# Score pass, value products, maxima and stack loads of two attention layers regrouped so that heads with shared keys go through TensorE together

**Profile.** How to read it: one execution, slowest core, us unless ns; L and a number is a source line. 1 busy time by engine, 2 the same in 40 slices (tenths; PEclk the granted TensorE clock), 3 DMA queues, 4 the chain that set the end, 5 groups by cost and what they waited for, 6 DMA issues and landing times.

```text
span 987.0 us, 10275 instructions
## 1 busy us (share of the span) xinstructions
PE 542.0 (55%) x3144; PEld 354.6 (36%) x3144; DVE 636.2 (64%) x1880; ACT 254.2 (26%) x664; POOL 520.1 (53%) x520
## 2 busy tenths in 40 slices
...
GB/s 259 74 175 151 139 128 105 151 67 128 90 169 211 96 137 166 141 132 117 115 167 131 135 130 139 155 131 108 152 174 151 120 90 212 124 118 1 59 28 11
DMA packets 48789, 125.49 MB, mean 127 GB/s; under 512 B 11739, under 2 KB 21531, under 8 KB 47678
## 3 DMA queue, kind: packets, MB, share of 16 engines
...
q10 hardware_dynamic: 600, 0.30, 0.1%
...
## 4 chain that ended last, share of the span: by engine, by line
DVE 32%; another core or an unknown queue 20%; PE 16%; issue 14%; DMA 8%; ACT 5%; SPq 2%; POOL 1%; ACTq 0%; DVEq 0%; POOLq 0%
DVE nmax L1185 6%; DVE acc L1177 5%; DVE z L1155 4%; DVE hot L1153 4%; PE experts L785 4%; DMA stackq<-scratchq 4%; DMA rows<-experts_table,idx 2%; PE turn L545 2%; ACT probs L945 2%; PE outs L723 2%; DVE topi L1061 2%; POOL rows L510 1%; ACT diag L999 1%; PE turn L640 1%
## 5 line engine op out<-in xcount | busy, mean ns | idle before, releaser
L510 POOL DMA_INDIRECT rows<-experts_table,idx x512 | 518.9, 1014 | 360.9 <-issue 155.0
L785 PE MATMUL experts<-rows,diag 128*128 128x256 f32 x384 | 140.7, 519 | 97.4 <-ACT diag L999 71.4
L945 ACT ACTIVATE probs<-scores 128x512 f32<-128x512 f32 (+1 forms) x192 | 98.7, 562 | 255.2 <-remote 173.8
L785 PEld LDWEIGHTS experts<-rows,diag 128*128 128x128 f32 x384 | 93.6, 259 | 129.7 <-ACT diag L999 78.9
L1177 DVE SCALAR_TENSOR_TENSOR acc<-rows,zs,acc 128x256 f32<-128x256 f32 x304 | 125.8, 477 | 6.3 <-remote 4.7
L1185 DVE TENSOR_REDUCE nmax<-turn 128x2 f32<-128x512 f32 x128 | 82.6, 683 | 64.7 <-remote 51.2
L640 PE MATMUL turn<-stackk,stackq 72*128 72x256 bf16 x256 | 58.7, 350 | 91.7 <-DVE nmax L1185 56.1
L688 PE MATMUL scores<-stackq,stackk 75*128 75x256 bf16 x256 | 53.1, 328 | 74.5 <-ACT probs L945 52.4
L1153 DVE TENSOR_TENSOR hot<-rows,h 128x1024 f32<-128x1024 f32 x64 | 77.9, 1217 | 15.1 <-remote 8.9
L1155 DVE TENSOR_REDUCE z<-hot 128x8 f32<-128x1024 f32 x64 | 78.1, 1220 | 2.6 <-DVE hot L1153 0.3
L1192 DVE TENSOR_REDUCE nmax<-turn 128x1 f32<-128x128 f32 (+1 forms) x128 | 37.5, 348 | 51.8 <-remote 24.8
...
## 6 DMA issues: line engine op xcount, KB each, us to landing
...
rows<-experts_table,idx POOLq DMA_INDIRECT x512
...
```

The lines of the kernel that those rows point to most:

```text
L510: nc.gpsimd.indirect_dma_start(rows[:, slot, c, :], None, tab, bass.IndirectOffsetOnAxis(ap=idx[:, b % 2, t, TOP * h + c:TOP * h + c + 1], ...
L785: ins = mm(experts[:, s // FH, :], diag[:, g % 2, k, :], rows[:, g % RING, k, PRIV:ROW], start=(s % FH == 0 and k == 0), stop=(s % FH == F ...
L945: fn(probs[:, at % PROBS, 0:width], scores[:, at % SCORES, 0:width], ACT.Exp).then_inc(exp_done[layer], 1)
```

**Old kernel.**

- median time: 977.09 us
- profiled execution: 988.99 us, span 987.0 us, mean granted TensorE clock 0.726
- PE busy: 542.0 us (55%), 3144 matmuls
- PEld busy (weight loads, overlap PE): 354.6 us (36%), 3144
- DVE busy: 636.2 us (64%), 1880 instructions
- ACT busy: 254.2 us (26%), 664
- POOL busy: 520.1 us (53%), 520
- chain that ended last: DVE 32%, unknown queue or core 20%, PE 16%, issue 14%, DMA 8%, ACT 5%, SP queue 2%
- of that chain, by line: nmax L1185 6%, acc L1177 5%, stackq load 4%, ACT probs L945 2%, PE outs L723 2%
- DMA traffic: 125.49 MB, mean 127 GB/s

**Computes.**

```python
x  = L0_attn_x                                # (4, 256, 256)
xn = _layernorm(x)
# layer 0: 32 heads of width 8, 8 key/value groups, full softmax over 256 keys, biases on q, k, v, out
s  = softmax(Q K_rep^T / sqrt(8)) @ V_rep @ wo + bo
# gate of layer 0: silu MLP, product-key lookup (8 heads, top 8 of 2048 experts), gathered rows
g  = silu(sum_hk silu(z * softmax(sc)) * up_embed[indices])
x  = x + s * g
xn = _layernorm(x)
# layer 1: 16 heads of width 16, 4 key/value groups (head = r * 4 + group), causal, linear position bias
s  = softmax(where(causal, q k^T / 4 + tril(s_pos - t_pos) * slope, -inf)) @ v @ Wo + bo
g  = silu(int8-quantised linear of xn)
x  = x + s * g
```

**Patch.**

- `sc0`: one matmul of 512 columns, a block of 128 keys stationary and two heads moving, in place of two matmuls of 256 columns for one head. `sc1`: units of one key group, one block of queries, one block of keys and four heads; 12 units a sequence in place of 16 heads; all units are 512 columns wide.
- `pv0`, `pv1`: a product starts once two units are exponentiated (AT_ONCE), with two matmuls of 512 columns in two strips, in place of eight matmuls of 256 columns (128 for some of layer 1) in four strips. A product frees two `probs` buffers.
- `max1`: 12 units in blocks of 128 queries by 128 keys, four heads side by side; one reduction of 512 elements in place of two of 128 and 256; the second diagonal block goes to a tile of its own and is merged before the maxima are split.
- Stack loads: six transfers a layer and sequence (three for queries, each with its source repeated; three for keys) in place of 18 (layer 0) or 16 (layer 1).
- Biases of `proj` and of the values of `qkv0`: one wide matmul ahead of the products. Weights are permuted on the host to fit.
- The four lists of calls are new throughout (the three long ones are left out below).

```diff
-RING, PROBS, SCORES, TURNS, OUT_HELD = 4, 4, 3, 3, 2
+UNITS = (H0, QUADS[1] * 3)
+IN_HALF = ((H0 // 2, H0 // 2), (QUADS[1], 2 * QUADS[1]))
+AT_ONCE = 2
+PRODUCTS = tuple(n // AT_ONCE for n in UNITS)
+FIRST_HALF = tuple(n // AT_ONCE for n, _ in IN_HALF)
+RING, PROBS, SCORES, TURNS = 4, 4, 3, 3
...
+def pair_of(n):
+    return n // 4, n % 4 // 2, n % 2
+def quad_of(n):
+    if n < QUADS[1]:
+        return n, 0, 0
+    k = n - QUADS[1]
+    return 2 * (k // 4) + k % 2, 1, k % 4 // 2
+def block_of(layer, a):
+    n, first = (sum(1 for p, _ in PAIRS[layer] if p in of) for of in ((a,), range(a)))
+    return slice(WIDTH[layer] * first, WIDTH[layer] * (first + n)), n
...
@@ load_stack
-                for n, (a, c) in enumerate(PAIRS[layer]):
-                    r = slice(hd * n, hd * (n + 1))
-                    sp.dma_start(stackk[layer][r, :, :], scratchk[layer][c].rearrange("(d g) t -> d g t", d=hd))\
+                for a in range(PARTS):
+                    r, n = block_of(layer, a)
+                    src = scratchq[layer][a].rearrange("(d h) c t -> d (h c t)", d=hd)
+                    dst = stackq[layer][r, :, :].rearrange("r h t -> r (h t)")
+                    sp.dma_start(dst, src.unsqueeze(1).broadcast_to([hd, n, src.shape[1]]))\
                         .then_inc(stack_in[layer], 16)
-                    sp.dma_start(stackq[layer][r, :, :], scratchq[layer][a].rearrange("(d h) c t -> d (h c) t", d=hd))\
+                    src = scratchk[layer][0:n].rearrange("c (d g) t -> d c (g t)", d=hd)
+                    sp.dma_start(stackk[layer][r, :, :].rearrange("r g t -> r (g t)"), src)\
...
@@ max1 (TensorE)
-                for t in range(TT):
-                    q, at, width = slice(t * P, (t + 1) * P), t * P, (t + 1) * P
-                    mm(ps[:, at:at + width], stackq[1][:, m, q], stackk[1][:, m % KV1, 0:width], start=True, stop=False)
-                    mm(ps[:, at:at + width], slopeq[r, m, q], slopek[r, 0:width], start=False, stop=False)
-                    ins = mm(ps[:, at + width - P:at + width], full(identb), full(maskb), start=False, stop=True)
+                mm(each, slopek[BIASES, q], slopeq[BIASES, QUAD * u:QUAD * (u + 1), k], start=True, stop=False)
+                for j in range(QUAD):
+                    ins = mm(ps[:, j * P:(j + 1) * P], stackq[1][:, QUAD * u + j, q], stackk[1][:, u, k], start=False,
+                             stop=tq != tk and j == QUAD - 1)
+                if tq == tk:
+                    ins = mm(each, full(identb), maskb[:, :].unsqueeze(1).broadcast_to([P, QUAD, P]), start=False, stop=True)
...
@@ sc0, sc1
-                for kc in range(TT):
-                    ins = mm(scores[:, a, kc * S:(kc + 1) * S], stackk[0][r, m // QUAD, kc * P:(kc + 1) * P], stackq[0][r, m, :],
-                             start=True, stop=True)
+                mm(scores[:, score_bank(0, UNITS[0] * b + m), :], stackk[0][r, u, kc * P:(kc + 1) * P], stackq[0][r, hd:hd + 2, :],
+                   start=True, stop=True).then_inc(scores_ready[0], 1)
...
+                mm(to, slopek[r, k], slopeq[r, hd, q], start=True, stop=False)
+                ins = mm(to, stackk[1][:, u, k], stackq[1][:, hd, q], start=False, stop=tq != tk)
+                if tq == tk:
+                    ins = mm(to, full(identb), maskT[:, :].unsqueeze(1).broadcast_to([P, QUAD, P]), start=False, stop=True)
...
@@ pv0, pv1
-                for kc in range(TT):
-                    for j in range(QUAD):
-                        slot = nth[0, H0 * b + QUAD * u + j] % PROBS
-                        ins = mm(outs[WIN * j:WIN * (j + 1), blk % OUT_HELD, :], v0[:, kc, lead:lead + WIN], probs[:, slot, kc * S:(kc + 1) * S],
-                                 start=(not second and kc == 0), stop=(second == 1 and kc == TT - 1))
+                for i in range(AT_ONCE):
+                    u, kc, pair = pair_of(AT_ONCE * n + i)
+                    second = u % QUAD // 2
+                    strip, lead = 2 * (u % 2) + pair, WIN * u + (0 if second else LEAD)
+                    ins = mm(outs[WIN * strip:WIN * (strip + 1), :], v0[:, kc, lead:lead + WIN],
+                             probs[:, nth[0, UNITS[0] * b + AT_ONCE * n + i] % PROBS, :],
+                             start=(not second and kc == 0), stop=(second == 1 and kc == TT - 1))
...
+                for i in range(AT_ONCE):
+                    u, tq, tk = quad_of(AT_ONCE * n + i)
+                    ins = mm(outs[WIN * u:WIN * (u + 1), :], v1[:, tk, WIN * u:WIN * (u + 1)],
+                             probs[:, nth[1, UNITS[1] * b + AT_ONCE * n + i] % PROBS, :], start=(tk == 0), stop=(tk == tq))
...
@@ max1 (VectorE)
-                for t in range(TT):
-                    ins = v.tensor_reduce(nmax[1][:, t, m:m + 1], ps[:, t * P:(2 * t + 1) * P], AX.X, ALU.max, negate=True)
+                to = nmaxd[:, hd] if tk else nmax[1][:, tq, hd]
+                v.tensor_reduce(to, ps[:, :].rearrange("p (j k) -> p j k", k=P), AX.X, ALU.max, negate=True)\
```

More of the change, by code:

```diff
@@ L30 @@
 SLOPES, SLOPE_ROWS = 64, 2 * PARTS
+BIASES = slice(0, SLOPE_ROWS)
 MAX_AT = (STACK0, SLOPES + SLOPE_ROWS)
@@ L62 @@
 PE_PLAN = """
[L63 to L92, removed]
@@ L106 @@
-    flip1:3.0 proj1:3.0
+    norm0:0.0 up:0.0 up:0.1 up:0.2 up:0.3 fold:0.0 down:0.0 sim:0.0 qkv0:0.0 keep:0.0 sim:0.1 add:0.0 add:0.1 max0:0.0 max0:0.1
+    max0:0.2 max0:0.3 max0:0.4 max0:0.5 add:0.2 max0:0.6 max0:0.7 max0:0.8 add:0.3 norm0:1.0 max0:0.9 max0:0.10 add:0.4 up:1.0
+    up:1.1 up:1.2 up:1.3 add:0.5 add:0.6 max0:0.11 max0:0.12 down:1.0 max0:0.13 max0:0.14 add:0.7 max0:0.15 max0:0.16 max0:0.17
+    max0:0.18 max0:0.19 max0:0.20 max0:0.21 max0:0.22 add:0.8 max0:0.23 max0:0.24 max0:0.25 max0:0.26 max0:0.27 max0:0.28
@@ new lines @@
+    max0:0.29 add:0.9 max0:0.30 max0:0.31 keep:1.0 sim:1.0 nm0:0.0 add:0.10 sim:1.1 sc0:0.0 sc0:0.1 sc0:0.2 sc0:0.3 pv0:0.0
+    sc0:0.4 sc0:0.5 pv0:0.1 sc0:0.6 sc0:0.7 add:0.11 pv0:0.2 pv0:0.3 sc0:0.8 sc0:0.9 sc0:0.10 sc0:0.11 pv0:0.4 sc0:0.12 sc0:0.13
+    pv0:0.5 sc0:0.14 sc0:0.15 pv0:0.6 sc0:0.16 sc0:0.17 pv0:0.7 sc0:0.18 add:0.12 pv0:0.8 sc0:0.19 sc0:0.20 sc0:0.21 pv0:0.9
+    sc0:0.22 sc0:0.23 pv0:0.10 sc0:0.24 sc0:0.25 add:0.13 pv0:0.11 pv0:0.12 sc0:0.26 add:0.14 sc0:0.27 sc0:0.28 sc0:0.29
@@ new lines @@
+    max0:1.30 max0:1.31 keep:2.0 norm1:0.0 sim:2.0 add:0.22 nm0:1.0 qkv1:0.0 sc0:1.0 sc0:1.1 sc0:1.2 turnq:0.0 add:0.23 sim:2.1
+    pv0:1.0 sc0:1.3 sc0:1.4 sc0:1.5 quant:0.0 pv0:1.1 sc0:1.6 pv0:1.2 sc0:1.7 sc0:1.8 add:0.24 pv0:1.3 sc0:1.9 sc0:1.10 sc0:1.11
+    pv0:1.4 sc0:1.12 pv0:1.5 sc0:1.13 sc0:1.14 sc0:1.15 max1:0.0 max1:0.1 pv0:1.6 pv0:1.7 sc0:1.16 sc0:1.17 add:0.25 sc0:1.18
+    sc0:1.19 pv0:1.8 sc0:1.20 max1:0.2 add:0.26 pv0:1.9 sc0:1.21 sc0:1.22 sc0:1.23 max1:0.3 max1:0.4 pv0:1.10 pv0:1.11 sc0:1.24
@@ new lines @@
+    nm1:0.0 max0:2.16 max0:2.17 max0:2.18 max0:2.19 max0:2.20 sc1:0.0 sc1:0.1 sc1:0.2 add:0.37 max0:2.21 max0:2.22 max0:2.23
+    pv1:0.0 sc1:0.3 sc1:0.4 sc1:0.5 max0:2.24 pv1:0.1 max0:2.25 max0:2.26 sc1:0.6 max0:2.27 sc1:0.7 add:0.38 max0:2.28 max0:2.29
+    pv1:0.2 max0:2.30 pv1:0.3 sc1:0.8 sc1:0.9 max0:2.31 sc1:0.10 keep:3.0 norm1:1.0 pv1:0.4 add:0.39 nm0:2.0 sim:3.0 sc1:0.11
+    sc0:2.0 sc0:2.1 sim:3.1 sc0:2.2 sc0:2.3 sc0:2.4 pv1:0.5 add:0.40 qkv1:1.0 pv0:2.0 pv0:2.1 sc0:2.5 sc0:2.6 ctx1:0.0 add:0.41
@@ L107 @@
+    norm1:3.0 pv1:2.4 sc1:2.10 sc1:2.11 pv1:2.5 qkv1:3.0 ctx1:2.0 flip1:2.0 proj1:2.0 max1:3.0 max1:3.1 max1:3.2 max1:3.3
+    max1:3.4 max1:3.5 max1:3.6 max1:3.7 max1:3.8 max1:3.9 max1:3.10 max1:3.11 turnq:3.0 quant:3.0 nm1:3.0 sc1:3.0 sc1:3.1
+    sc1:3.2 sc1:3.3 pv1:3.0 sc1:3.4 sc1:3.5 pv1:3.1 sc1:3.6 sc1:3.7 sc1:3.8 pv1:3.2 sc1:3.9 pv1:3.3 sc1:3.10 sc1:3.11 pv1:3.4
+    pv1:3.5 ctx1:3.0 flip1:3.0 proj1:3.0
 """
 ACT_PLAN = """
-    init:0.0 norm0:0.0 up:0.0 init:0.1 up:0.1 up:0.2 init:0.2 fold:0.0 up:0.3 down:0.0 sim:0.0 texp:0.2 qkv0:0.0 keep:0.0
@@ L110 @@
[L110 to L114, removed]
@@ L115 @@
-    sc0:0.26 sc0:0.27 texp:1.1 sc0:0.28 tanh:0.13 sc0:0.29 sc0:0.30 sc0:0.31 ev0:0.1 diag:0.13 tanh:0.14 diag:0.14 qkv0:1.0
-    norm0:2.0 tanh:0.15 up:2.0 flip0:0.0 diag:0.15 up:2.1 tanh:0.16 diag:0.16 proj0:0.0 gate:0.1 up:2.2 tanh:0.17 diag:0.17
-    up:2.3 tanh:0.18 diag:0.18 tanh:0.19 diag:0.19 tanh:0.20 diag:0.20 tanh:0.21 diag:0.21 norm1:0.0 tanh:0.22 diag:0.22
-    down:2.0 tanh:0.23 diag:0.23 qkv1:0.0 nm0:1.0 gate:1.0 sim:2.0 sc0:1.0 sc0:1.1 sc0:1.2 sc0:1.3 keep:2.0 turnq:0.0 tanh:0.24
@@ L140 @@
-    turnq:3.0 quant:3.0 out1:3.0 nm1:3.0 sc1:3.0 sc1:3.1 sc1:3.2 sc1:3.3 sc1:3.4 sc1:3.5 sc1:3.6 sc1:3.7 sc1:3.8 sc1:3.9
-    sc1:3.10 ev1:3.0 sc1:3.11 sc1:3.12 sc1:3.13 sc1:3.14 sc1:3.15 ev1:3.1 flip1:3.0
+    init:0.0 norm0:0.0 init:0.1 up:0.0 up:0.1 up:0.2 init:0.2 up:0.3 fold:0.0 down:0.0 sim:0.0 texp:0.2 qkv0:0.0 keep:0.0
+    sim:0.1 texp:0.3 tanh:0.0 diag:0.0 tanh:0.1 diag:0.1 texp:0.1 tanh:0.2 diag:0.2 tanh:0.3 diag:0.3 tanh:0.4 diag:0.4
```

(103 more changed lines are left out.)

203 lines of the change are left out of this document (98 added, 105 removed).

**Predicted.** No engine alone was taken to bound the kernel; the chain alternates between VectorE, TensorE, ScalarE and stack loads. 977 - 16 (loop) - 16 (loads) - 4 (layer 1's end) gave about 941, forecast as 945 us for unpriced gathers, range 908 to 985.

**Effect.** New time over old: 1.0095, so slower.

Over 26 runs of each, the kernel before takes 989.78 us (median; 973.21 to 1008.07) and the changed kernel 995.24 us (981.05 to 1019.88); the ratio is 1.0095, with a 95% interval of 1.0057 to 1.0134. This ratio compares the faster executions of the two kernels, so it is not the quotient of the medians, and the profiled executions shown here, 987.0 and 994.3 us, are both among the slower ones. The forecast was 945 us from 977, a ratio of 0.967.

What follows compares the result with a forecast made beforehand.

Steps and rivals of the forecast that it cites:

- Layer 1's passes keep their columns but lose two thirds of their matmuls in the second pass: Layer 1, last 60 us: fewer matmuls and fewer, wider VectorE reductions were to save 4 us beside the load.
- The stack loads: Stack loads of both layers: six issues rather than 16 or 18 save about 4 us each, half of eight exposed, 16 us.
- A load of 8.62 us: Last sequence's stack loads: layer 0's was said to land 8.62 us after its issue, layer 1's 4.15 us after.
- The opened loop: Layer 0's second pass: exponentials no longer wait for whole products; 0.5 us gained a quad of heads, 16 us in all.
- The halved strips: Layer 0's value products on TensorE: losing half the parallel strips takes them from 46.1 us to about 92 us.
- The prediction's rival at 1007 us: TensorE: halved strips add 46 us, gather ring stalls, only loads' 16 us saved; slower by over 2% had chance 0.15.

**Why the prediction was wrong.**

The main cause of the measured outcome is one that the prediction did not see, and that the list of changes does not name: the change gave the position bias matmuls of layer 1 6 and 9 rows in place of 70 and 73. With the full rows put back, and only a small table of constants added for it, the changed kernel went from 1.0095 to 0.9868 of the kernel before. The few rows thus cost about 22 us and turned a gain of 1.3% into a loss of 1%. With the few rows put alone into the kernel before, it became 3.8% slower.

The base of the forecast, 977 us, was the median of three runs; 26 runs gave 989.78. So the forecast is judged by its ratio, 0.967, against 1.0095.

- **"Layer 1's passes keep their columns but lose two thirds of their matmuls in the second pass", counted with VectorE's fewer reductions as 4 us saved at the end: this step failed.** Columns and matmuls were counted rightly, and VectorE's reductions of layer 1 fell from 44.6 to 32.4 us, but rows were not counted. The stretch behind the last store of query parts, which holds only the end of layer 1 of the last sequence, took 66.8 us in the changed kernel, 59.7 before and 55.1 with the full rows put back, so 12 of the 22 us are lost there. TensorE loses about 0.11 us on each change between a full matmul and one of 6, 9 or 64 rows: a block of the first pass (one unit of four heads) took 1.50 us in place of 1.28 at the same clock. At 0.22 us for each of the 96 matmuls that is 21 us of TensorE's time, an estimate from the blocks. That it comes near the 22 us measured proves nothing: only 24 of the 96, 5.3 us, lie in the last stretch, the others run beside other work, and the clock has a part. For the kernel before with few rows the same estimate gives 256 x 0.22 = 56 us, and 38 were measured. The Trainium skill, TensorEngine Tiling (Array Packing), Key Properties, states that changing the tiling mode drains TensorE. It does not say that a matmul of few rows is such a change; if one of up to 64 rows is and one of 70 is not, the traces agree with it, with 1.51 us a block at 64 rows and 1.28 at 70.
- **The clock of the last passes was left out.** In the last first pass of the changed kernel the granted clock stayed at 0.50 with TensorE busy throughout, and rose only after 967 us, in the second pass. With 70 rows, as in the kernel before, it reached 1.00 within that pass. The pass took 17.1 us with 6 rows and 11.4 with 70; of these 5.7 us, 12 blocks x 0.22 = 2.6 us are by the same estimate the losses at the changes. The other 3.1 us are left to the clock, a remainder and no measurement, for with 70 rows VectorE and no longer TensorE set the pace. The losses and the low clock came together in every run here, and no run parts them for the whole kernel.
- **The stack loads, 16 us by four exposed loads of 4 us: this term was wrong.** The last load did become 3.6 us shorter, 12.5 to 8.9 us, so the size of that one was right. But with the wide loads alone the kernel took 1.0032 of the time before (0.9978 to 1.0086), where 16 us would be 0.984. Taking half of the loads as exposed was a guess; that a load which ends earlier is taken up by the next wait of the overlapped sequences is likely, but not shown. A load of 8.62 us, which the prediction read as layer 0's, is layer 1's of the third sequence: 16 issues lead up to it, and layer 1's first pass waits for it.
- **The opened loop, 16 us by a guess of 0.5 us for each of 32 groups of four heads: its mechanism is seen, its gain is not.** In layer 0 the waits of TensorE's score matmuls for exponentials fell from 52.4 to 5.7 us, and the second passes of the four sequences, from the first score matmul to the last product, took 298 us in all in place of 334. But TensorE's waits for VectorE's maxima rose from 56.1 to 88.1 us, the second passes of the third and fourth sequence started 29 and 33 us later, and the last gather of the 64 groups came at 882.6 us after 880.6. What the whole change gives with full rows is 1.3%, 13 us, where the sum had 16 + 16 + 4 = 36. The share of the loop, and of the new orders in it, was not measured.
- **The halved strips, doubling the products to 92 us in layer 0: too high.** They took 77.2 us, and in both layers 106 in place of 64. Shortening the products by 26 us gave back about 7 us (ratio 1.0026, 0.9978 to 1.0074, against 1.0095). The prediction's rival at 1007 us, which put a loss of 30 us down to the strips, had the right sign by luck: the main loss has another cause.
